# The places that a sorting stage leaves alone: carried by GpSimd between two rooms

### What does this kernel compute?

```python
h = jnp.maximum(_layernorm(x), 0.0)
row, col = src, dst
cur = h
for t in range(2):
    m_input = jnp.concatenate([cur[col], cur[row], edge_weight1], axis=1)
    messages = m_input @ msg_W[t].T + msg_b[t]
    agg = jax.ops.segment_sum(messages, row, num_segments=12500)
    cur = _gru_cell(agg, cur, gru_Wih[t], gru_bih[t], gru_Whh[t], gru_bhh[t])
out = x + cur
```

### Which lines change?

The network's stages now go back and forth between two rooms for each plane: VectorE writes both the minima and the maxima of a stage straight to the other room, and no copy brings minima back. The places that a stage does not compare have to reach the other room too: GpSimd copies them, one plane after the other, and VectorE waits for these copies before the next stage of the same plane. GpSimd in turn waits for VectorE's previous stage of the plane. The last stage before the layout by residue writes into that layout, and the very last stage writes the pairs in place, so the copies for both are gone. ScalarE keeps only its other work, spread differently over the steps. In the preparation VectorE folds the weights before it builds the words, and in the block behind the network the scale of the edge weights is applied by one more VectorE instruction for each of four groups instead of by a scaled identity on TensorE.

```diff
-        lows = [[room[:, b * RUN:(b + 1) * RUN] for b in range(2)] for room in (dst_i[:].bitcast(F32), attr_room)]
+        LAST_STEP = FIRST_STEPS + sum(len(stage) for stage in LAST_STAGES[:-1])
+        assert SORTED % 4 == 0 and SORTED <= NT * H and len(STAGES) % 2 == 1 and len(LAST_STAGES) % 2 == 1
+        here = [planes[:, v, 0:SORTED] for v in range(2)]
+        there = [dst_i[:].bitcast(F32), attr_room[:, 0:SORTED]]
+        final = planes[:].rearrange("p v n -> p (v n)")[:, 0:2 * SORTED].rearrange("p (n v) -> p n v", v=2)
...
+        def in_order(t, at, blocks, run):
 
             if blocks == 1:
-                return t[:, v:v + 1, at:at + run]
-            return t[:, v, at:at + blocks * 2 * run].rearrange("p (b x) -> p b x", b=blocks)[:, :, 0:run]
-
-        def packed(t, blocks, run):
-            return t[:, 0:blocks * run].rearrange("p (b x) -> p b x", b=blocks)
-
-        by_residue = late[:].rearrange("p v (b a) -> p v b a", b=4)
-
-        def in_residues(v):
-
-            return planes[:, v, 0:SORTED].rearrange("p (a b) -> p b a", b=4)
-
-        def steps():
-
-            n = 0
-            for stage in STAGES:
-                before = n
+                return t[:, at:at + run].rearrange("p (o x) -> p o x", o=1)
+            return t.rearrange("p (c x) -> p c x", x=run)[:, at // run:at // run + 2 * blocks - 1:2, :]
+
+        def to_residues(t, at, blocks, run):
+
+            return t.rearrange("p (b a) -> p a b", b=4)[:, at // 4:at // 4 + 2 * blocks - 1:2, :]
+
+        def in_residues(t, rows, at, run):
+            return t.rearrange("p (b a) -> p b a", b=4)[:, rows, at:at + run]
+
+        def in_pairs_at(v, rows, at, run):
+            return final[:, :, v].rearrange("p (a b) -> p b a", b=4)[:, rows, at:at + run]
...
+        # left_in_order(stage), left_in_residues(stage): the places of a plane that no step of the stage compares, as (start, blocks, length) or (rows, start, length)
...
+        def stages():
+
+
+            n, now, other = 0, here, there
+            for k, stage in enumerate(STAGES):
+                last = k == len(STAGES) - 1
+                to, other = (late_rooms, other) if last else (other, now)
+                put = to_residues if last else in_order
+                ops = []
                 for place, reach, blocks, run in stage:
-                    yield n, before, blocks, run, [runs(planes, v, at, blocks, run) for v in range(2) for at in (place, place + reach)]
+                    ops.append((n, blocks * run, [[f(t[v], at, blocks, run) for f, t in ((in_order, now), (put, to)) for at in (place, place + reach)]
+                                                  for v in range(2)]))
                     n += 1
-            for stage in LAST_STAGES:
-                before = n
+                yield ops, [[(in_order(now[v], *left), put(to[v], *left)) for left in left_in_order(stage)] for v in range(2)]
+                now = to
+            other = here
+            for k, stage in enumerate(LAST_STAGES):
+                last = k == len(LAST_STAGES) - 1
+                to, other = other, now
+
+                def put(v, *where):
+                    return in_pairs_at(v, *where) if last else in_residues(to[v], *where)
+
+                ops = []
                 for low, high, shift, run in stage:
-                    blocks = len(range(4)[low])
-                    yield n, before, blocks, run, [by_residue[:, v, rows, at:at + run] for v in range(2)
-                                                   for rows, at in ((low, 0), (high, shift))]
+                    at = [(low, 0, run), (high, shift, run)]
+                    ops.append((n, len(range(4)[low]) * run, [[in_residues(now[v], *where) for where in at] + [put(v, *where) for where in at]
+                                                              for v in range(2)]))
                     n += 1
-
-        WIDE = [n for n, _, blocks, run, _ in steps() if blocks * run >= 1024]
+                yield ops, [[(in_residues(now[v], *left), put(v, *left)) for left in left_in_residues(stage)] for v in range(2)]
+                now = to
+
...
 # GpSimd
+                steps_done, moves_done = 0, [0, 0]
+                pool.wait_ge(words_ready, 3)
+                pool.wait_ge(pads_ready, 2)
+                for ops, moves in stages():
+                    if ops[0][0] == FIRST_STEPS - 1:
+                        pool.wait_ge(stray_ready, 4)
+                        pool.wait_ge(low_ready, 2)
+                    if ops[0][0] == LAST_STEP:
+                        for v in range(2):
+                            pool.wait_ge(passed[v], 2 * steps_done)
+                            pool.wait_ge(carried[v], moves_done[v])
+                    for v in range(2):
+                        wait(pool, passed[v], 2 * steps_done)
+                        wait(pool, carried[v], moves_done[v])
+                        for source, target in moves[v]:
+                            nc.gpsimd.tensor_copy(target, source).then_inc(carried[v], 1)
+                        moves_done[v] += len(moves[v])
+                    steps_done += len(ops)
...
 # ScalarE
-                    act.wait_ge(lows_ready[0], n + 1)
-                    act.wait_ge(highs_ready[0], n + 1)
-                    nc.scalar.activation(low_a, packed(lows[0][n % 2], blocks, run), ACT.Copy).then_inc(lows_back[0], 1)
-                    act.wait_ge(lows_ready[1], n + 1)
-                    act.wait_ge(highs_ready[1], n + 1)
-                    nc.scalar.activation(low_b, packed(lows[1][n % 2], blocks, run), ACT.Copy).then_inc(lows_back[1], 1)
-                    if n in WIDE:
-                        first_job(WIDE.index(n))
-                        second_job(WIDE.index(n))
+                        count_below(EARLY + COUNTING.index(job))
+                    if NORMS <= job < HIGH:
+                        normed(some(job - NORMS, 8))
+
+                steps_done = 0
+                for ops, _ in stages():
+                    wait(act, passed[0], 2 * steps_done)
+                    steps_done += len(ops)
+                    for n, _, _ in ops:
+                        if n in WIDE:
+                            job_of(WIDE.index(n))
...
 # VectorE
-                    if n == FIRST_STEPS:
-                        dve.wait_ge(stray_ready, 4)
-                        dve.wait_ge(low_ready, 1)
-                        dve.wait_ge(lows_back[0], n)
-                        dve.wait_ge(highs_ready[0], n)
-                        nc.vector.tensor_copy(by_residue[:, 0], in_residues(0)).then_inc(regrouped, 1)
-                        dve.wait_ge(regrouped, 2)
-                    wait(dve, lows_back[0], max(before, n - 1))
-                    wait(dve, highs_ready[0], before)
-                    nc.vector.tensor_tensor(packed(lows[0][n % 2], blocks, run), low_a, high_a, ALU.min).then_inc(lows_ready[0], 1)
-                    wait(dve, lows_back[1], max(before, n - 1))
-                    wait(dve, highs_ready[1], before)
-                    nc.vector.tensor_tensor(packed(lows[1][n % 2], blocks, run), low_b, high_b, ALU.min).then_inc(lows_ready[1], 1)
-                    dve.wait_ge(lows_ready[0], n + 1)
-                    nc.vector.tensor_tensor(high_a, low_a, high_a, ALU.max).then_inc(highs_ready[0], 1)
-                    dve.wait_ge(lows_ready[1], n + 1)
-                    nc.vector.tensor_tensor(high_b, low_b, high_b, ALU.max).then_inc(highs_ready[1], 1)
...
+                    if ops[0][0] == LAST_STEP:
+                        for v in range(2):
+                            dve.wait_ge(passed[v], 2 * steps_done)
+                            dve.wait_ge(carried[v], moves_done[v])
+                    for n, _, places in ops:
...
+                        for v, (low, high, low_to, high_to) in enumerate(places):
+                            wait(dve, carried[v], moves_done[v])
+                            wait(dve, passed[v], 2 * steps_done)
+                            nc.vector.tensor_tensor(low_to, low, high, ALU.min).then_inc(passed[v], 1)
+                            nc.vector.tensor_tensor(high_to, low, high, ALU.max).then_inc(passed[v], 1)
+                    steps_done += len(ops)
+                    moves_done = [done + len(some_moves) for done, some_moves in zip(moves_done, moves)]
...
 # the block behind the network
-                sp.wait_ge(paired, 2)
-                te.wait_ge(unit_ready, 2)
-                        last = nc.tensor.matmul(ps_attr[k % 2][0:SLOTS, i * C:(i + 1) * C], slots_of[0:C, s // 2, s % 2, :, 1], unit_ident[0:C, 0:C],
+                        last = nc.tensor.transpose(ps_attr[k % 2][0:SLOTS, i * C:(i + 1) * C], slots_of[0:C, s // 2, s % 2, :, 1], ident[0:C, 0:C])
-                nc.scalar.activation(pairs[:, :, 1].rearrange("p (a b) -> p b a", b=4), by_residue[:, 1], ACT.Copy).then_inc(paired, 1)
```

(178 more changed lines are left out.)

### What did one profiled run look like?

One profiled execution on the slowest core, in us unless ns is written; L12 is line 12 of the kernel. 1 busy time (PEld: TensorE's weight loads), 2 busy tenths in 40 slices (PEclk: granted clock), 3 DMA queues, 4 the chain that ended last, 5 costly groups with the idle time before them and its releaser, 6 DMA issues. The chain is left out here.

```text
span 2527.2 us, 126687 instructions
## 1 busy us (share of the span) xinstructions
PE 1680.1 (66%) x47358; PEld 1542.1 (61%) x47358; DVE 2189.5 (87%) x3764; ACT 2095.5 (83%) x4268; POOL 616.9 (24%) x853
## 2 busy tenths in 40 slices
PE   0000000000055799999999999968899999999996
PEld 0000000000022589999999999967899999999996
DVE  7888878899534689999999999967799999999996
ACT  4777896888523689999999999968899999999996
POOL 1000000000160234545454445430122222222222
PEclk9999999999999999999999999989999999999998
DMA  6000002110130466666666666636566676777673
GB/s 133 5 0 0 0 0 59 24 23 14 64 89 12 156 210 220 226 222 230 225 227 226 226 228 226 222 126 228 201 240 240 240 239 241 240 240 241 241 240 119
DMA packets 175418, 400.71 MB, mean 159 GB/s; under 512 B 73071, under 2 KB 76789, under 8 KB 174855
## 3 DMA queue, kind: packets, MB, share of 16 engines
q1 hardware_dynamic: 116907, 204.17, 25.2%
q0 software_dynamic: 57296, 195.19, 22.9%
q10 hardware_dynamic: 1132, 0.27, 0.1%
HBM read 384.63 MB, written 14.57 MB: 158 GB/s over the span
## 5 line engine op out<-in xcount | busy, mean ns | idle before, releaser
L1148 ACT ACTIVATE rows<-ps_rows 128x512 f16<-128x512 f32 x2744 | 1450.3, 636 | 67.2 <-PE ps_rows L1071 43.5
L1088 PE MATMUL ps_sum<-rows,src 128*64 128x132 f16 (+1 forms) x21952 | 1153.7, 225 | 31.1 <-ACT rows L1148 16.0
L1088 PEld LDWEIGHTS ps_sum<-rows,src 128*64 128x64 f16 x21952 | 904.0, 142 | 44.0 <-ACT rows L1148 24.4
L1241 DVE TENSOR_TENSOR src<-iota_units,src_lane 128x2048 f16<-128x2048 f16 (+1 forms) x784 | 862.4, 1100 | 40.6 <-PE ps_sum L1088 40.4
L1071 PE MATMUL ps_rows<-rows_next,dst 128*64 128x128 f16 x10976 | 548.5, 220 | 27.2 <-DVE dst L1232 20.5
L1071 PE MATMUL ps_rows<-rows_now,dst 128*64 128x128 f16 x10976 | 543.3, 219 | 20.4 <-DVE dst L1232 10.0
L1232 DVE TENSOR_SCALAR dst<-lanes,lane_no 128x2048 f16<-128x2048 f16 (+1 forms) x784 | 533.0, 680 | 3.4 <-DMA lanes<-lanes_dram 3.2
L808 PE MATMUL ps_src<-ident,late 112*64 112x112 f32 x98 | 38.8, 396 | 701.5 <-DVE taken L882 701.5
L808 PEld LDWEIGHTS ps_src<-ident,late 112*64 112x64 f32 x98 | 12.6, 129 | 728.8 <-issue 690.0
L1071 PEld LDWEIGHTS ps_rows<-rows_next,dst 128*64 128x64 f16 x10976 | 413.5, 112 | 50.2 <-issue 25.7
L1071 PEld LDWEIGHTS ps_rows<-rows_now,dst 128*64 128x64 f16 x10976 | 409.0, 111 | 43.5 <-issue 15.2
(11 more groups left out here) (185 smaller groups left out, 2122.1 us busy)
## 6 DMA issues: line engine op xcount, KB each, us to landing
lanes<-lanes_dram POOLq DMA_DIRECT2D x294, 512.0 KB, 4.7
lanes<-lanes_dram SPq DMA_DIRECT2D x294, 512.0 KB, 4.6
lanes<-lanes_dram POOLq DMA_DIRECT2D x98, 256.0 KB, 4.1
lanes<-lanes_dram SPq DMA_DIRECT2D x98, 256.0 KB, 3.8
rows_now<-parts_dram SPq DMA_DIRECT2D x112, 32.0 KB, 1.7
rows_next<-parts_dram SPq DMA_DIRECT2D x112, 32.0 KB, 3.7
parts_dram<-rows_now SPq DMA_DIRECT2D x1, 3136.0 KB, 16.2
sorted_dram<-planes SPq DMA_DIRECT2D x1, 3136.0 KB, 11.7
```

What stands on the lines that cost most here:

```text
L1088: last = nc.tensor.matmul(ps_sum[b][at, 0:width], hot[:, at], row, start=(j == 0), stop=(j == J - 1))
L1148: nc.scalar.activation(rows[:, (u + NU * b) % ring, 0:n, 0:2 * H], cut(ps_rows[(u + NU * b) % 4][:])[:, 0:n, :], ACT.Copy).then_inc(rows_r ...
L1241: nc.vector.tensor_tensor(src1[q][:, 0:len(units)], iota_units[:].rearrange("p (o l) k -> p o l k", o=1) .broadcast_to([P, len(units), P, ...
```

### What were the times without the change?

| what | value |
|---|---|
| time, median of three | 2527.45 us (2527.44 to 2528.83) |
| the profiled execution: time, and its span | 2528.77 us, span 2527.2 us |
| busy in the span: VectorE, ScalarE, TensorE, GpSimd | 87%, 83%, 66%, 24% |
| stretch 130 to 400 us: VectorE, ScalarE, GpSimd busy | 219.84, 215.85, 0.00 us |
| stretch 400 to 560 us: VectorE, ScalarE, GpSimd busy | 146.75, 128.50, 0.00 us |
| stretch 560 to 640 us: VectorE, ScalarE, GpSimd busy | 77.74, 66.93, 0.00 us |
| first comparison begins, last one ends | 54.18 us, 664.4 us |

### What was expected?

VectorE's comparisons were taken to bound the kernel from 54 to 664 us; minus 58 us of waits and weaving, plus 100 us of GpSimd's copies, gave about 42 us more, 2570 us, between 2470 and 2620 us.

### What happened to the run time?

Faster: a run takes 2.4% less time than it did.

The changed kernel takes 2464.76 us (median of four runs, 2462.17 to 2474.86) against 2528.14 us for the kernel before beside it: a ratio of 0.9756, with a 95% interval of 0.9729 to 0.9784, or about 63 us less. The profiled executions have spans of 2460.7 and 2527.2 us, 66.5 us apart.

| stretch, by VectorE's instructions | before, us | after, us | difference |
|---|---|---|---|
| start to the first comparison of the network | 54.2 | 56.6 | +2.4 |
| first comparison to the end of the last one | 610.3 | 602.1 | -8.2 |
| end of the network to the first instruction on gathered words | 38.1 | 29.5 | -8.6 |
| the block behind the network, to the first instruction of the message rounds | 146.6 | 96.0 | -50.6 |
| message rounds to the end | 1678.0 | 1676.5 | -1.5 |

What follows compares the result with a forecast made beforehand.

Steps and rivals of the forecast that it cites:

- the list of what the change removes: In the network: VectorE's waits for ScalarE, 51.5 us, and ScalarE's weaving of the pairs at the end, 6.7 us; together 58 us.
- two terms of the network's sum: Network: minus 58 us of waits and weaving removed, plus 100 us of GpSimd's copies added; about 42 us more.
- GpSimd's copies and VectorE's comparisons exclude each other: Network stages: a GpSimd copy and a VectorE comparison lock each other out, so the copies' 100 us add to the comparisons.
- Its size: GpSimd's copies in the network: about 80,000 places a lane in some 260 copies, about 83 us, with handoffs 100 us.
- an allowance for handing over: GpSimd's copies in the network: a further handoff for each small copy, raising the estimate from about 83 to 100 us.
- What the new order saves: Network: VectorE's waits for ScalarE of 29.8, 8.0, 7.1 and 6.6 us, plus 6.7 us of weaving; 58 us.
- The rival that was named: Network: comparisons leave GpSimd's copies alone, nearly all 58 us stays, 2475 us; faster by over 0.2% had chance 0.33.

### Why was the prediction wrong?

**The main cause was not in the sum at all.** The change also replaced, in the block behind the network, TensorE's float32 multiplication by a scaled identity with a transpose, for one more VectorE instruction in each of four groups. The forecast described the network as the place where all is decided ("all that follows needs their result") and priced only what the change did there; it put this block at nothing, without a reason. But in that block VectorE was waiting for TensorE: 71.5 us in 25 waits, one for each pack of four slots (a slot is a tile of 112 by 64 words), in the trace of the kernel before. With the transpose a slot takes TensorE 0.38 us, later 0.19 us, and not 0.89 us, and that wait is 15.9 us; the added instructions give some 5 us of it back (VectorE's busy time in the block is 66.7 us and was 62.0 us). The kernel before with this one block changed took 2474.74 us against 2527.25 us, 52.5 us less; the whole change gave 63 us. This is the main cause of the outcome, and the step that failed is the list of what the change removes, which left it out.

Of the 105 us between the forecast of 2570 us and the measured 2464.76 us this block is about half. The other half are two terms of the network's sum that had the wrong size, each told below. The lengths of stretches there come from one profiled execution of each kernel, so their sums are good to a few us.

**That GpSimd's copies and VectorE's comparisons exclude each other was right.** What had suggested it was a memset that ended only after a VectorE instruction; a memset only writes, and that instruction was not a comparison, so the step from there to copies and comparisons was a guess that held. With GpSimd carrying, comparisons with a 512-place copy beside them took 0.42 us more and those with a 256-place copy 0.21 us more than with ScalarE carrying, a 64-place copy that fell due beside a 6.77 us instruction of VectorE was recorded with 6.7 us, and with the carrying moved to ScalarE the kernel took 2405.45 us where the changed kernel took 2464.76 us. VectorE hardly waits in the trace (2.9 us in the whole network): the cost sits inside its busy time, in longer comparisons. The Trainium skill ("SBUF — State Buffer", Who interferes with whom) says that a VectorE instruction with two SBUF inputs contends with a GpSimd instruction that reads SBUF. The trace agrees, by these 0.42 and 0.21 us.

**Its size was put too high.** The forecast took 83 us for about 80,000 places, at the pace of a memset of 512 places that lasted 0.53 us (1.03 ns a place), and 100 us with an allowance for handing over. The count was right: the trace has 282 copies of 81,924 places in all. But by the comparisons a place cost 0.82 ns, and the network took 602.1 us with GpSimd carrying and 538.5 us with ScalarE: 64 us. A copy of 512 places that got in at once is recorded with 0.61 us (at 70.70 us in the changed kernel), yet the comparison beside it became only 0.39 us longer; so the length of a lone instruction overstates what it costs the other engine, and the allowance was for something that the rows do not show.

**What the new order saves was put somewhat too low.** The forecast was 58 us: 51.5 us of VectorE's waits for ScalarE, from four lines of them, and 6.7 us of weaving the pairs. Over the whole network VectorE was idle for 73 us before (busy for 537.0 of 610.3 us) and, with ScalarE carrying, for 0.4 us (538.1 of 538.5). So without the cost of GpSimd's copies the network is 72 us shorter, and all of it is waits, the small ones too; the copy of a plane that is gone saves 3.4 us, but the comparisons that write into the other layouts became longer by more. And the gathered words came 8.6 us sooner after the network's end, since no weaving is left. So in the network and the store behind it 72 + 9 us were won and 64 us paid, where the forecast had 58 and 100: a gain of 17 us by these traces, of which the later start of the network (2.4 us) took some. The kernel with the network's change alone took 2515.23 us, 12 us less than before, not 42 more. With the measured sizes this part alone would have made the forecast faster, and with the block added it comes to 2528 - 12 - 52 = 2464 us.

**The rival that was named** (copies and comparisons run side by side, 2475 us) came near the measured time by luck: copies and comparisons did not run side by side, and the block that brought most of the gain was not in it.

### What carries over to other kernels?

Price every block that a diff touches, by the waits of its own stretch, and do it before the block that the change is about: a line that swaps one TensorE operation for another was worth four times the reordering of a 600 us network. Work given to an idle GpSimd is not free beside VectorE instructions that read two tensors from SBUF; look for its price in the length of those instructions and not in waits, and give the work to ScalarE where it has room. A scaled identity that turns a float32 tile on TensorE can be worth replacing by a plain transpose, with the scale put into an elementwise instruction that is there anyway.

### What did the runs show of the hardware that was not expected?

Where a copy ran beside each comparison, its cost to the comparison was proportional to its size: 0.63 us for 768 places (a comparison of 1792 places took 2.64 us, not 2.01), 0.42 for 512, 0.21 for 256, 0.10 for 128 (1664 places: 1.97, not 1.87 us).

But a copy does not always get in. At the network's start one of 512 places fell due during a comparison and is recorded with 10.71 us, while the nine comparisons that followed ran back to back at their undisturbed lengths (1.74, 1.21 and 0.67 us). It ended only once VectorE had to wait for it, for 0.51 us. The kernel with the network's change alone has the same 10.71 us. Why later copies got in with each comparison and this one did not is open. The timeline after, 59 to 72 us:

```profile
60.05 10.71 POOL L617 COPY planes<-dst_i 128x512 f32<-128x512 f32 x1 [3.94 <-DVE dst_i L785]
...
69.60 0.67 DVE L785 TENSOR_TENSOR planes<-attr_room 128x512 f32<-128x512 f32 x1
70.70 0.61 POOL L617 COPY planes<-attr_room 128x512 f32<-128x512 f32 x1
70.79 1.60 DVE L784 TENSOR_TENSOR dst_i<-planes 128x1024 f32<-128x1024 f32 x1 [0.51 <-POOL planes L617]
```

Comparisons that write the pairs in place, to every eighth word, are slower without any copy in play: 896 places took 1.77 us, in the changed kernel and with ScalarE carrying alike, where the kernel before took 1.08 us. The eight of them cost 5.5 us more, less than the weaving that they replace. The four that write into the layout by residue took 3.25 to 3.31 us at 1788 places, against 2.01 us before: 5 us more, where the copy of a plane by VectorE that they replace took 3.4 us.

TensorE's granted clock was lower in the block with its work shorter. The stretches of the changed kernel (us, then busy time of TensorE, its weight loads, VectorE, ScalarE and GpSimd, TensorE's granted clock, the DMA engines' share, GB/s):

```profile
712.00:716.00 4.00, 0.00 (x0) 0.00 (x0) 3.90 (x4) 1.19 (x1) 3.39 (x3) 0.50 0.58 96
716.00:720.00 4.00, 3.13 (x17) 2.91 (x18) 1.58 (x3) 0.70 (x2) 3.39 (x3) 0.50 0.45 105
...
724.00:728.00 4.00, 0.90 (x8) 0.68 (x8) 2.27 (x5) 2.51 (x5) 3.00 (x4) 1.00 0.33 89
```

TensorE had been idle from the end of the first group's packs at 704.6 us until 716.9 us; at 712 to 720 us it was granted 0.50, the lower of its two levels (1.2 GHz), and while the second group's packs ran it came back to the upper one (2.4 GHz). Over the whole block the granted clock was 0.69 (696 to 784 us); before it was 1.00 (702 to 849 us). With this block alone changed it was 0.71, with the network alone changed 1.00. The transposes start 0.19 us apart at 717 us and 0.10 us apart at 723 us, so some of the remaining 15.9 us of waits may belong to the lower clock. But between 697 and 702 us they are 0.19 us apart too while the record says 1.00; what held them there, and so how much the clock cost, is open.
